# Output projection of a transformer layer in seven half-size products for eight, token tiles in pairs, residual in sixteen pieces

**Profile.** How to read it: one execution, slowest core, us unless ns; L and a number is a source line. 1 busy time by engine, 2 the same in 40 slices (tenths; PEclk the granted TensorE clock), 3 DMA queues, 4 the chain that set the end, 5 groups by cost and what they waited for, 6 DMA issues and landing times.

```text
span 1397.0 us, 18555 instructions; the slowest of 8 cores (1394.1 to 1397.0 us)
## 1 busy us (share of the span) xinstructions
PE 1363.5 (98%) x6368; PEld 617.5 (44%) x6368; DVE 915.5 (66%) x905; ACT 505.1 (36%) x618; POOL 116.7 (8%) x216
## 2 busy tenths in 40 slices
PE   5899999999999999999999999999999999999997
PEld 1344444444444344544444444444444444444443
DVE  0054789888988944575947847738649469477256
ACT  0010788888888800552022031030130220310333
POOL 6000011000000100111010100000100101000000
PEclk9999999999999999999999999999999999999999
DMA  9970366211011592777464563754554654736534
GB/s 137 165 136 0 64 73 79 35 24 31 16 31 61 91 228 44 136 139 122 72 106 76 87 110 61 107 86 80 91 91 70 99 89 76 113 54 108 88 91 181
DMA packets 35673, 123.94 MB, mean 89 GB/s; under 512 B 4096, under 2 KB 5632, under 8 KB 33536
## 3 DMA queue, kind: packets, MB, share of 16 engines
q0 software_dynamic: 31552, 104.87, 47.0%
q1 hardware_dynamic: 4032, 17.89, 3.5%
HBM read 210.83 MB, written 8.39 MB: 157 GB/s over the span
## 4 chain that ended last, share of the span: by engine, by line
PE 93%; DMA 3%; DVE 1%; POOL 1%; ACT 1%; issue 1%; DVEq 0%; ACTq 0%; POOLq 0%
PE ps L385 27%; PE ps L417 24%; PE ps L323 8%; PE ps L258 8%; PE ps L273 7%; PE ps L297 7%; PE ps L449 3%; PE ps L215 3%; PE ps L219 3%; DMA wks<-wk 3%; PE ps L282 1%; PE ps L334 1%; DVE accD L637 0%; DMA wb<-w 0%; ACT P L488 0%
## 5 line engine op out<-in xcount | busy, mean ns | idle before, releaser
L488 ACT ACTIVATE P<-ps 128x1024 bf16<-128x1024 f32 x256 | 261.0, 1024 | 37.6 <-PE ps L273 32.1
L760 DVE TENSOR_TENSOR rall<-rall,ps 128x1024 f32<-128x1024 f32 x196 | 238.8, 1219 | 45.4 <-PE ps L417 35.9
L385 PE MATMUL ps<-x,wa 128*128 128x512 f16 x1024 | 227.4, 379 | 0.0
L534 ACT ACTIVATE tmp<-ps 128x1024 f32<-128x1024 f32 x48 | 49.1, 1023 | 473.0 <-PE ps L385 472.8
L417 PE MATMUL ps<-wb,d 128*128 128x512 f16 x896 | 207.1, 379 | 0.0
L745 DVE TENSOR_TENSOR tmp<-ps,tmp 128x1024 f32<-128x1024 f32 x48 | 58.8, 1224 | 192.9 <-PE ps L385 189.5
L385 PE MATMUL ps<-xt,wa 128*128 128x512 f16 x768 | 170.8, 379 | 0.0
L417 PE MATMUL ps<-wb,ds 128*128 128x512 f16 x672 | 156.5, 379 | 1.0 <-DVE ds L737 0.9
L273 PE MATMUL ps<-qr,kv 128*128 128x512 bf16 x512 | 152.1, 379 | 1.9 <-ACT P L488 1.7
L385 PEld LDWEIGHTS ps<-x,wa 128*128 128x128 f16 x1024 | 100.2, 98 | 120.3
L297 PE MATMUL ps<-P,kv 128*128 128x512 bf16 x512 | 152.3, 379 | 0.7 <-ACT P L488 0.7
(11 more groups left out here) (75 smaller groups left out, 1150.1 us busy)
## 6 DMA issues: line engine op xcount, KB each, us to landing
wa<-w POOLq DMA_DIRECT2D x64, 512.0 KB, 8.0
wb<-w POOLq DMA_DIRECT2D x64, 512.0 KB, 6.5
wqs<-wq POOLq DMA_DIRECT2D x16, 512.0 KB, 6.7
rall<-xn SPq DMA_DIRECT2D x8, 1024.0 KB, 9.8
rall<-b1f POOLq DMA_DIRECT2D x8, 1024.0 KB, 9.4
out<-rall SPq DMA_DIRECT2D x14, 512.0 KB, 2.7
xo<-xT POOLq DMA_DIRECT2D x8, 512.0 KB, 62.3
woA<-wo POOLq DMA_DIRECT2D x16, 256.0 KB, 8.4
```

What stands on the lines that cost most here:

```text
L385: mm = T.matmul(ps[:, a * B:(a + 1) * B], ws0[s][WA[p]][:, a, c, :], X1[OPB[p]][:, c, :], start=first and c == 0, stop=c == 7, skip_group_ ...
L488: SC.activation(p_tile(t, 0, 2), PT[t % 2].ap(), AF.Exp, scale=SCALE).then_inc(expd, 1)
L760: DV.tensor_tensor(dst, dst, ps_of(p, k).ap().rearrange("p (a c) -> p a c", c=B), ADD).then_inc(f2_add, 1)
```

**Timings so far.**

| what | before |
|---|---|
| median of 3 runs | 1397.35 us |
| profiled execution, slowest core | 1397.0 us (core 6; the cores span 1394.1 to 1397.0) |
| TensorE busy | 1363.5 us, 98% |
| VectorE busy | 915.5 us, 66% |
| ScalarE busy | 505.1 us, 36% |
| granted TensorE clock, 500 to 720 us | 1.00 |
| DMA | 123.94 MB moved, 89 GB/s over the span |
| chain that ended last | PE 93%; L323 (output projection) 8%, L385 and L417 (FFN) 27% and 24% |

**Task.**

```python
# x: (4, 2048, 2048); 16 query heads of 128, 4 key/value heads
a = attention(x, W_q, W_k, W_v) @ W_o           # rotary embedding, softmax, no mask
x = layernorm(x + a)
X = x.astype(float16)
D = gelu(X @ W0.T + bias0).astype(float16)      # 8192 wide
x = layernorm(x + (D @ W1.T + bias1).astype(float16))
```

**Patch.**

`W_o` and `att` become fp16 and the projection becomes 28 products `(k, p)`: k is the block of 512 output columns and the token pair within each half (`k // 2` the 1024 columns, `k % 2` the pair), p = 1 to 7 the product; each has 16 matmuls and fills one PSUM tile for two token tiles. VectorE forms four sums of `att` and eight of `W_o`, and adds each product into `rall`. The second weight half loads after the last attention unit, the residual comes in sixteen pieces, and buffers move. Token tiles finish in pairs, transposes stand in another order, those of tiles 4 to 7 among the first FFN products. ScalarE's normalising of `r` (`r_norm`) moves: 0 and 1 stay early, 2 to 7 stand between the copies and GELUs of the first FFN products. The calls of the first `x_sum`, `w_sum(0, 2)` and later, and `f1_sum` of the first stage stay in their order. (`wo_tile` and VectorE's old loop over the 16 tiles, which go, are in the kernel above.)

```diff
+    att = at("att", [128, H, Q], F16, 32)
+    WT = [at(f"wt{i}", [128, 8, B], F16, 8 * i) for i in range(3)]
+    WO = [[at(f"wo{u}{i}", [128, 8, B], F16, o) for i, o in enumerate(kbs)] + WT
+          for u, kbs in enumerate(((164, 172, 180, 188), (136, 164, 144, 152)))]
+    SA = {n: at(f"sa{n}", [128, 8, B], F16, o) for n, o in (("s1", 64), ("s2", 72), ("s4", 80))}
+    R_KB = ((24, 88), (28, 92), (128, 196), (132, 200), (96, 120), (100, 124), (104, 108), (112, 116))
+    rall = at("rall", [128, 45, 1024], F32, 24)
...
-    SLOT_KB = ((128, 132, 136, 140, 144, 148, 152), (156, 160, 24, 28, 60, 88, 92))
+    SLOT_KB = ((140, 144, 68, 72, 84, 152, 156), (148, 64, 76, 80, 60, 160, 136))
...
+    O_SEQ = ((0, 1), (1, 1), (0, 2), (1, 2), (0, 5), (1, 5), (0, 6), (1, 6), (0, 3), (1, 3),
+             (0, 7), (1, 7), (0, 4), (1, 4),
+             (2, 1), (2, 2), (3, 1), (2, 5), (2, 6), (2, 3), (3, 2), (2, 7), (3, 5), (3, 6), (3, 3),
+             (3, 7), (2, 4), (3, 4))
...
+    def o_ps(k, p):
+        return PT[k % 2] if p in (1, 6, 7, 4) else PT[2 + k % 2]
...
+        def o_product(k, p):
+            u, i = k // 2, O_POS[(k, p)]
+            ps = o_ps(k, p)
+            before = [j for j in range(i) if o_ps(*O_SEQ[j]) is ps]
+            if before:
+                e.wait_ge(r_add, before[-1] + 1)
+            elif p == 2:
                 e.wait_ge(norm, NU)
+                if k == 1:
+                    e.wait_ge(lnd_s, NU)
+            if p in SUM_OF:
+                e.wait_ge(asum, SUM_OF[p])
+            if p in SUM_OFB:
+                e.wait_ge(osum, 4 * u + SUM_OFB[p])
+            elif u:
+                e.wait_ge(d_woB[WB[p]], 16)
+            elif k == 0 and p == 1:
+                e.wait_ge(d_woA, 16 * 8)
+            if p == 4:
+                e.wait_ge(norm, NU)
+            for a, t in enumerate(PAIRS[1 if p in (5, 7, 4) else 0][k % 2]):
+                for c in range(8):
+                    mm = T.matmul(ps[:, a * B:(a + 1) * B], a_op(p, c, t), WO[u][WB[p]][:, c, :],
+                                  start=p in (1, 2, 5) and c == 0, stop=c == 7, skip_group_check=True)
             mm.then_inc(wo_mm, 1)
...
         def transposes(t):
             e.wait_ge(x_bf, t + 1)
-            if t:
-                e.wait_ge(x1ev, 2 * t)
-            else:
+            if t == 0:
                 e.wait_ge(d_id, 16)
+                e.wait_ge(r_add, o_val(2, 3))
+            if t == 3:
+                e.wait_ge(r_add, o_val(3, 3))
+            b = tr_bank(t)
             for dc in range(DC):
-                mm = T.transpose(PTB[:, dc * 128:(dc + 1) * 128], xbf[t % 2][:, dc * 128:(dc + 1) * 128], idn.ap())
+                if dc % 8 == 0 and t not in (0, 3):
+                    e.wait_ge(x1ev, 2 * t + dc // 8 - 1 if b == tr_bank(t - 1) else 2 * t - 2)
+                mm = T.transpose(PTB[b][:, dc * 128:(dc + 1) * 128], xbf[t % 2][:, dc * 128:(dc + 1) * 128], idn.ap())
                 if dc % 8 == 7:
                     mm.then_inc(x_tr, 1)
-        for j in range(2 * NT):
-            wo_tile(j)
-            if j == 0:
+        TR_AFTER = {(3, 5): (0,), (3, 6): (1,), (2, 4): (2, 3)}
+        for k, p in O_SEQ:
+            o_product(k, p)
+            if (k, p) == (0, 1):
                 den(NU - 1)
-            if j > NT:
-                transposes(j - NT - 1)
+            for t in TR_AFTER.get((k, p), ()):
+                transposes(t)
...
-            if i == 1:
-                transposes(NT - 1)
+            for t in {1: (4,), 2: (5,), 3: (6, 7)}.get(i, ()):
+                transposes(t)
...
+        def r_norm(t):
             e.wait_ge(x_bf, t + 1)
             e.wait_ge(ln_nm, t + 1)
             e.wait_ge(a_rstd, t + 1)
-            SC.activation(r[t], r[t], AF.Identity, bias=nmr[:, t:t + 1],
-                          scale=rstd[:, t:t + 1]).then_inc(r1n, 1)
+            SC.activation(rt(t), rt(t), AF.Identity, bias=nmr[:, t:t + 1], scale=rstd[:, t:t + 1]).then_inc(r1n, 1)
+        e.wait_ge(consts, 2)
+        ln_rstd(0)
+        ln_rstd(1)
+        evac(0)
+        r_norm(0)
+        evac(1)
+        r_norm(1)
+        ln_rstd(2)
+        ln_rstd(3)
+        evac(2)
+        evac(3)
+        ln_rstd(4)
+        ln_rstd(5)
...
         copy(0, "a1")
-        evac(NT - 1)
+        ln_rstd(6)
+        ln_rstd(7)
+        evac(4)
+        r_norm(2)
+        evac(5)
+        r_norm(3)
+        evac(6)
+        evac(7)
         gelu_of(0, "11")
         copy(1, "a1")
+        r_norm(4)
+        r_norm(5)
         gelu_of(1, "11")
         copy(0, "t5")
         copy(0, "u2")
         gelu_of(0, "22")
         copy(1, "t5")
+        r_norm(6)
+        r_norm(7)
...
+        def half_of(t, row):
+            return att[:, 8 * t:8 * t + 8, row * B:(row + 1) * B]
+        def a_sum(n):
+            a11, a12, a21, a22 = half_of(0, 0), half_of(1, 0), half_of(0, 1), half_of(1, 1)
+            s1, s2, s4 = (SA[k].ap() for k in ("s1", "s2", "s4"))
+            dst, a, b, op = ((s1, a21, a22, ADD), (s2, s1, a11, SUB), (a21, a11, a21, SUB), (s4, a12, s2, SUB))[n - 1]
+            if n == 1:
+                e.wait_ge(norm, NU)
+            if n in (2, 3, 4):
+                e.wait_ge(asum, min(n - 1, 2))
+            DV.tensor_tensor(dst, a, b, op).then_inc(asum, 1)
+        def o_sum(u, n):
+            W = WO[u]
+            dst, a, b = ((4, 1, 0), (5, 3, 4), (1, 3, 1), (6, 2, 5))[n - 1]
+            if u == 0 and n == 1:
+                e.wait_ge(q_mm, NU)
+                e.wait_ge(d_woA, 16 * 8)
+            if u:
+                for k in {1: (0, 1), 2: (3,), 4: (2,)}.get(n, ()):
+                    e.wait_ge(d_woB[k], 16)
+                if n != 3:
+                    e.wait_ge(wo_mm, o_val(1, {1: 5, 2: 6, 4: 4}[n]))
+            if n in (2, 4):
+                e.wait_ge(osum, 4 * u + n // 2)
+            DV.tensor_tensor(W[dst].ap(), W[a].ap(), W[b].ap(), SUB).then_inc(osum, 1)
+        def o_add(k, p):
+            i = O_POS[(k, p)]
+            row, col = {1: (0, 0), 2: (0, 0), 6: (0, 1), 3: (0, 1), 5: (1, 1), 7: (1, 1), 4: (1, 0)}[p]
+            ta, tb = PAIRS[row][k % 2]
+            ua, ub = ru(ta, k // 2), ru(tb, k // 2)
+            dst = rall[:, ua:ub + 1:ub - ua, col * B:(col + 1) * B]
+            e.wait_ge(wo_mm, i + 1)
+            if p in (1, 5):
+                e.wait_ge(d_r[ta][k // 2], 16)
+                e.wait_ge(d_r[tb][k // 2], 16)
+            if i:
+                e.wait_ge(r_add, i)
+            DV.tensor_tensor(dst, dst, o_ps(k, p).ap().rearrange("p (a c) -> p a c", c=B), ADD).then_inc(r_add, 1)
+        def o_stats(k, p):
+            e.wait_ge(r_add, o_val(k, p))
+            for t in PAIRS[0 if p == 3 else 1][k % 2]:
+                for col in {3: (0, 1), 7: (1,), 4: (0,)}[p]:
+                    stats(t, 2 * (k // 2) + col)
+        def token_norm(t):
+            shift(t)
+            if t >= 2:
+                e.wait_ge(x_tr, 2 * (t - 1))
+            if t == 1:
+                e.wait_ge(wo_mm, o_val(3, 1))
+            DV.tensor_scalar(xbf[t % 2].ap().rearrange("p (a c) -> p a c", c=1024), rt(t), mv[:, t, 0:1],
+                             rstd[:, t:t + 1], ALU.subtract, ALU.mult).then_inc(x_bf, 1)
+        o_add(0, 1)
+        normalise(NU - 1)
+        a_sum(1)
+        o_add(1, 1)
+        o_sum(0, 1)
...
+        o_add(0, 7)
+        o_stats(0, 7)
+        o_sum(1, 1)
+        o_add(1, 7)
+        o_stats(1, 7)
+        o_sum(1, 2)
+        o_add(0, 4)
+        o_stats(0, 4)
+        o_sum(1, 3)
+        o_add(1, 4)
+        o_stats(1, 4)
+        o_sum(1, 4)
...
+        o_add(2, 7)
+        o_stats(2, 7)
+        o_add(3, 5)
+        o_add(3, 6)
+        o_add(3, 3)
+        o_stats(3, 3)
+        aggr(2)
+        aggr(3)
+        o_add(3, 7)
+        token_norm(2)
+        token_norm(3)
+        o_stats(3, 7)
+        w_sum(0, 1)
+        o_add(2, 4)
+        o_stats(2, 4)
+        aggr(4)
+        aggr(5)
+        w_sum(0, 3)
+        o_add(3, 4)
+        o_stats(3, 4)
+        aggr(6)
+        aggr(7)
+        for t in range(4, NT):
+            token_norm(t)
...
-        for k in range(4):
-            load(0, k)
-        load(1, 0)
-        load(1, 1)
+        for k in (0, 1, 3, 2):
+            if k == 1:
+                e.wait_ge(wo_mm, o_val(1, 1))
+                e.wait_ge(osum, 1)
+            GP.dma_start(out=WO[1][k].ap(), in_=wo[1, k]).then_inc(d_woB[k], 16)
+        for p, which in ((1, ((0, 0),)), (2, ((0, 1), (1, 0))), (5, ((1, 1), (0, 2))), (6, ((0, 3), (1, 2))), (3, ((1, 3),))):
+            e.wait_ge(wo_mm, o_val(3, p))
+            for u, k in which:
+                load(u, k)
         for t in range(NT):
-            if t == NT - 2:
-                e.wait_ge(wo_mm, 2 * NT)
-                load(1, 2)
-                load(1, 3)
             e.wait_ge(r1n, t + 1)
-            GP.dma_start(out=r[t], in_=b1f.partition_broadcast(128), accum_op=ALU.add).then_inc(d_bias, 16)
```

(158 more changed lines are left out.)

**Estimate beforehand.** TensorE was taken to bound the projection stretch and the time afterwards; about 3 us of the 13.9 saved stay, but late w1 pieces leave a net delay of 13: 1397.4 + 13 = 1410 us, range 1398 to 1419.

**Outcome.** The kernel now needs 3.2% more time.

| | before | after |
|---|---|---|
| median | 1397.34 us | 1441.95 us (1441.34 to 1442.12) |
| ratio | | 1.0315 (95%: 1.0301 to 1.0329) |
| profiled execution, slowest core | 1397.0 us | 1439.6 us (core 7) |
| spans of the cores | 1394.1 to 1397.0 | cores 0 to 5: 1415.7 to 1419.3; cores 6 and 7: 1436.7 and 1439.6 |
| mean granted TensorE clock | 0.996 to 0.997 | cores 0 to 5: 0.984 to 0.988; cores 6 and 7: 0.970 and 0.968 |

The change is 44.6 us slower, outside the forecast range (1398 to 1419). The spans already say that two things are mixed in it: some 20 us that every core has, and some 20 us more on a few cores only.

A forecast was written before the change was run, and what follows sets the result against it.

The forecast's parts named there:

- main mechanism: Start of the FFN: GpSimd issues w1 pieces behind two late bias additions; VectorE stands still, delaying TensorE 13 to 15 us.
- 13 us forecast: Whole kernel: net delay added to 1397.4 us, with the projection stage's saving already counted.
- the wait for the w1 pieces: FFN round 1, counted from 0: TensorE's seventh product starts near 661 us, where before it started near 646.
- the term: Before the wb sum: last normalisings end near 637.5 us, then two bias transfers and two w1 pieces land near 654.5.
- The saving inside the stage: Projection: dropping 64 of 512 matmuls is worth 13.9 us at most, of which about 3 us are left.
- The named waits: Projection stage: 3 us for PSUM; last four tiles' transposes, evacuation and first x sum bare before the first FFN product.
- The forecast of the other side: FFN start: w1 pieces land in time, the stage's saving survives at 3 to 5 us, 1393 us; chance of faster 0.13.

**Why the prediction was wrong in size, and right in its main mechanism.**

The result was 44.6 us slower for 13 us forecast. Of it, 24.6 us (ratio 1.018) come again when the same kernel is timed once more, beside the kernel before at 1398.64 us; 18.7 us, the difference of the two medians, do not. Against the 13 us forecast the 24.6 are some 11 too many: some 7 because, the long wait apart, 3 us were to be gained and 3.8 were lost, and some 5 because the wait for the w1 pieces, which stands in the 13 with about 16 us, cost 21.

**Main cause, forecast and confirmed: the w1 pieces queued behind two late bias additions, 21 of the 24.6 us.** GpSimd issues the bias additions before the first w1 pieces, and the change moves the last two ScalarE normalisings, on which these additions wait, behind a copy of the FFN. So the w1 pieces were issued at 643 us and not at 625, behind two transfers of 1 MB, and took 21.0 us to land instead of 8.7. VectorE, which works in order, stood 25 us before its sum of w1 pieces, and TensorE 19.1 us. Issuing the w1 pieces ahead of the last two bias additions, and nothing else, took the kernel from 1.018 to 1.0027 times the kernel before: some 21 us, though the two were timed on different chips. On one chip, in two kernels that differ in this order alone (both with one VectorE sum moved ahead), the ratio fell from 1.0145 to 1.000, some 20 us. Moving only those two normalisings in the kernel before, without any of the new projection, cost 21.8 us. The Trainium skill, "DMA: Bandwidth & Descriptors", in "Two DMAs through the same engine are not ordered", states that within one queue of one DMA engine descriptors start in order, though they are pipelined. The trace fits this, as the loads issued behind the additions took 21.0 us.

**The size of that wait was too small.** The prediction had the w1 pieces landed near 654.5 us and product 7 of the second round of FFN products at 661, 15 us later than before. The trace of a core with a full clock has the sum at 660.85 and the product at 666.96, 6 us later: two bias additions and the first w1 pieces needed 20 us from the first issue (640.49) to the sum, with the DMA engines busy nearly throughout, where the term counted 17, and the first addition was issued 3 us later than the 637.5 that the term began with. And TensorE restarted at half clock, which the term had left out: 5.24 us for a product of 3.62.

**The saving inside the stage was put too high.** 64 matmuls of 0.217 us fewer, 13.9 us, was right as a bound, and the prediction left 3 us of it. In fact nothing was left: without the long wait the kernel still took 1.0027 times the old time, 3.8 us more. Between the first projection matmul and the first product on summed x, eight cores of the changed kernel needed 131.6 to 134.5 us, where the kernel before needed 131.9. The named waits were there (3.0 us for PSUM behind VectorE's adds, 3.7 us for the first x sum), but one was missed: VectorE's first FFN sum stands behind the last token tile's normalising, which itself waits for a transpose; TensorE waited 2.9 us for it. And the half clock, 1.2 GHz, followed these waits: behind the 2.9 us on five of the eight cores (4.98 to 6.53 us for a product of 3.62, while the other three took 3.61), behind the 3.7 us on all. As an estimate, the waits of core 0 up to there come to 11.2 us (3.0, 3.7, 2.9 and 1.6 for transposes) and its half clock to 4.0; with the 2.5 us that were still waited for the w1 pieces when they were issued early, that is 17.7, and less 13.9 it gives the 3.8 us. Moving that one sum ahead of the normalising brought 3.7 us on the same chip; with the w1 pieces early as well the kernel was level with the kernel before (1.000, 0.9988 to 1.0012). The Trainium skill, "TensorE: Matmul & The Clock Gate", in "What's actually happening", states that the array runs at 1.2 or 2.4 GHz by how busy it lately was; the trace agrees for these two levels (granted 0.50 and 1.00).

**What the prediction had not at all: a third level of the clock.** In the first timing two to six cores of each execution had spans some 20 us above the others, and the slowest core sets the time. In the profile these cores, 6 and 7, stood at a granted clock of 0.81 from 630 to 788 us, but for the half level at and after the long wait: 78 matmuls in 20 us for 94. In this timing all four executions of the changed kernel had such cores, and none of the four of the kernel before (0.996 on average in its profile). But in the second timing none of the changed kernel's eight cores had it in four executions. And a lower clock is not the changed kernel's alone: in later timings the kernel before had one execution with cores 4 to 7 at 1418 to 1444 us, the other four at 1394 to 1396, and one with the same four at 1665 to 1681 us and a mean granted clock of 0.81 to 0.82. The Trainium skill, "TensorE: Matmul & The Clock Gate", in "Seeing it yourself", tells of a current limiter that takes a whole die to 13/16, 81.2%, once three of its cores run dense matmuls. The level agrees with the 0.81, and the last execution has a whole die at it; the rest does not agree, since cores 4 and 5 of the same die kept 1.00 beside 6 and 7, and all eight cores of the kernel before ran dense matmuls at a mean of 0.996. In the changed kernel it began some 20 us ahead of the long wait, so that wait did not start it. What did stays open. The two kernels of the first timing differ in the short waits and in all else that was changed, and none was timed there with the change and without those waits. The short waits alone don't bring the fall on everywhere: with only the w1 pieces issued early they are all there, and in four of seven executions no core took longer than 1401.6 us. Nor did the half clock behind the 2.9 us wait lead to it, as core 6, which fell, was at full clock there.

The forecast of the other side, that the w1 pieces land in time after all, did not come about.

**What to carry to other kernels.**

When an instruction moves later in one engine's list, look for what waits on it in the list of another: here a DMA issuer put the next weights behind it, and 4 us of ScalarE work cost 21 us of TensorE. Issue first what the critical engine needs next, and what only has to be done some time (a bias addition) after it. Seven products for eight bring their eighth only if VectorE has room for the sums and the adds; where it fills the stage (19 of every 20 us from 500 to 540 us), the saving comes back as waits, and a wait can be dearer than its length, as here the matmuls behind most of them ran at half clock.

**What the runs showed of the hardware.**

- On one core a wait of 2.9 us of TensorE was followed by a granted clock of 0.51 in the next 5 us, and 16 matmuls took 6.53 us for 3.62. The same wait in the same execution left three of the eight cores at the full clock (3.61 us). After the 19.1 us wait it was 8 matmuls, 0.43 us apart, before the full clock came back.
- Between 630 and 788 us two cores at once were granted a clock of 0.81, matmuls 0.26 us apart, but for the half level around the long wait, while the other two of their die went back to 1.00. Four executions of one kernel had 2, 2, 6 and 4 cores some 20 us behind in the first timing, and four in the second had none.
- Two accumulating 1 MB DMAs and six 512 KB loads behind them kept the 16 DMA engines busy almost without a gap from 643 to 662 us, and 3.51 MB moved from 640 to 662 us (160 GB/s); the median load landed after 21.0 us.
